# A low-rank layer's gate products between projections, and constant products at nine waits of TensorE

### What is the reference?

```python
x = _layernorm(x + part(x, ...), axis=-1)
```

```python
logits = (x_flat @ Wr.T + br) / TEMPERATURE
probs = jax.nn.softmax(logits, axis=-1)
expert_idx = jnp.argmax(probs, axis=-1)
expert_weight = jnp.max(probs, axis=-1)
h = jnp.einsum('nd,erd->ner', x_flat, A)      # 8 experts of rank 64
y = jnp.einsum('ner,eor->neo', h, B) * SCALING
sel = jnp.take_along_axis(y, expert_idx[:, None, None], axis=1)[:, 0, :]
out_flat = sel * expert_weight[:, None]
```

### Which lines change?

Three things are changed: the order of steps in part 8, the count of products at two places that had some, and new calls of `keep_busy` at seven places.

```diff
@@ def l2_ffn
         yield "gates", c, 1
-        for m in range(4):
-            yield "proj", c.ap, m, 1
-        for h in range(2):
-            yield "gate_turn", c, h
-            for m in range(4):
-                yield "masks", c, m, h
+        yield "proj", c.ap, 0, 1
+        yield "gate_turn", c, 0
+        for m in range(3):
+            yield "proj", c.ap, m + 1, 1
+            yield "masks", c, m, 0
+        yield "masks", c, 3, 0
+        yield "gate_turn", c, 1
         first, tail = self.norms(c)
-        yield from self.projection(c.o, ([], first))
+        yield from self.projection(c.o, ([("masks", c, m, 1) for m in range(4)], first))
         return tail
@@ def norm_centre
         if h == 1 and c.n in (4, 5, 7, 10):
-            self.keep_busy(4)
+            self.keep_busy(9 if c.n == 5 else 4)
@@ def norm_scale
         if c.n in (4, 7, 10):
-            self.keep_busy(4)
+            self.keep_busy(7 if (c.n, h) == (4, 1) else 4)
@@ def scores
+        if c.n == 3 and b == 0:
+            self.keep_busy(5)
@@ def spread
+        if (m, h) == (0, 0):
+            self.keep_busy(3)
@@ def fglu
+        if (f, h) == (0, 0):
+            self.keep_busy(4)
@@ def efold
+        if p == 0:
+            self.keep_busy(2)
@@ def fold
+        if p < 2 and p + half < 2:
+            self.keep_busy(3 + 2 * p)
@@ def combine
         if b == 0:
+            if c.n == 5:
+                self.keep_busy(5)
             self.wait_ge(self.at("given", c.n, c.NT - 1))
             self.keep_busy(18 if c.n == 11 else 6)
```

### What does the profiler show before the change?

One profiled execution on the slowest core, in us unless ns is written; L12 is line 12 of the kernel. 1 busy time (PEld: TensorE's weight loads), 2 busy tenths in 40 slices (PEclk: granted clock), 3 DMA queues, 4 the chain that ended last, 5 costly groups with the idle time before them and its releaser, 6 DMA issues.

```text
span 3094.4 us, 37343 instructions
## 1 busy us (share of the span) xinstructions
PE 2879.3 (93%) x14562; PEld 1807.5 (58%) x14562; DVE 1385.0 (45%) x2755; ACT 1006.8 (33%) x2950; POOL 555.0 (18%) x518
## 2 busy tenths in 40 slices
PE   8999989999999999999998999999999888888888
PEld 4555555555666565687554455555545556666666
DVE  4410464403745556410457767665467661111115
ACT  2210362101733333322262322332144633333331
POOL 0000020000200000143023222110000216656640
PEclk9999999999899999999999999999999989999998
DMA  4101111100011110485200011011001027754456
GB/s 171 38 31 48 55 55 68 50 17 0 24 40 48 36 50 29 141 314 188 67 23 21 14 34 36 26 45 41 21 28 52 22 84 253 250 190 152 133 165 158
DMA packets 66675, 249.09 MB, mean 80 GB/s; under 512 B 26554, under 2 KB 28602, under 8 KB 53764
## 3 DMA queue, kind: packets, MB, share of 16 engines
q1 hardware_dynamic: 31776, 177.88, 17.1%
q0 software_dynamic: 31344, 65.30, 6.3%
q10 hardware_dynamic: 3380, 3.53, 0.4%
HBM read 274.53 MB, written 42.13 MB: 102 GB/s over the span
## 4 chain that ended last, share of the span: by engine, by line
PE 76%; DVE 10%; ACT 7%; another core or an unknown queue 2%; DMA 2%; issue 1%; POOL 0%; SPq 0%; ACTq 0%; POOLq 0%; DVEq 0%
PE P L1029 31%; PE P L1033 12%; PE P L1415 10%; PE P L1301 4%; PE P L1039 4%; PE P L1283 4%; ACT A L1562 4%; PE P L1041 1%; ACT A L1475 1%; DMA W<-outputs 1%; PE P L1274 1%; DVE A L2056 1%; DVE A L2054 1%; DVE A L2055 1%; PE P L1264 1%
## 5 line engine op out<-in xcount | busy, mean ns | idle before, releaser
L1029 PE MATMUL P<-A,W 128*128 128x400 f32 x1680 | 610.1, 503 | 5.4 <-DVE A L1980 2.9
L1029 PEld LDWEIGHTS P<-A,W 128*128 128x128 f32 x1680 | 317.4, 191 | 245.1 <-issue 7.0
L1475 ACT ACTIVATE A<-P 128x400 f32<-128x400 f32 (+6 forms) x535 | 278.9, 535 | 549.9 <-PE P L1301 170.8
L1029 PE MATMUL P<-X,W 128*128 128x400 f32 x816 | 304.8, 510 | 11.3 <-DMA W<-weights 8.5
L2328 DVE TENSOR_TENSOR A<-P,A 128x128 f32<-128x128 f32 (+1 forms) x141 | 44.8, 318 | 553.9 <-ACT A L1728 498.5
L2389 POOL TENSOR_TENSOR A<-A,small 100x1600 f32<-100x1600 f32 x32 | 91.6, 2863 | 1068.4 <-DVE small L1920 1068.4
L1029 PEld LDWEIGHTS P<-X,W 128*128 128x128 f32 x816 | 154.5, 193 | 129.1 <-issue 15.7
L1562 ACT ACTIVATE A<-A,small 100x100 f32<-100x100 f32 (+1 forms) x640 | 227.4, 365 | 2.2 <-DVE small L1915 2.2
L1039 PE MATMUL P<-C,A 128*128 128x128 f32 (+5 forms) x1511 | 212.5, 263 | 16.1 <-DVE A L1960 4.9
L1039 PEld LDWEIGHTS P<-C,A 128*128 128x128 f32 (+5 forms) x1511 | 171.3, 143 | 64.9 <-issue 39.9
L1033 PE MATMUL P<-A,W 128*128 128x400 f32 x496 | 207.0, 499 | 0.0
(11 more groups left out here) (287 smaller groups left out, 4394.9 us busy)
## 6 DMA issues: line engine op xcount, KB each, us to landing
W<-weights SPq DMA_DIRECT2D x60, 1024.0 KB, 4.8
A<-experts SPq DMA_DIRECT2D x16, 1536.0 KB
W<-experts SPq DMA_DIRECT2D x28, 768.0 KB
KT<-experts SPq DMA_DIRECT2D x15, 768.0 KB
W<-weights SPq DMA_DIRECT2D x17, 640.0 KB, 3.9
A<-experts SPq DMA_DIRECT2D x14, 768.0 KB
A<-outputs SPq DMA_DIRECT2D x12, 768.0 KB
W<-outputs SPq DMA_DIRECT2D x8, 768.0 KB
```

What stands on the lines that cost most here:

```text
L1029: self.e.matmul(out, a, b, start=i == 0, stop=False)
L1475: self.e.activation(out, in_, ACT.Copy).then_inc(*self.of(*item))
```

### How long did it take before?

| | |
|---|---|
| measured time, median of 3 runs | 3107.21 us (3099.11 to 3118.73) |
| the profiled execution's own time | 3096.22 us |
| its span | 3094.4 us |
| TensorE matmul busy | 2879.3 us (93%) |
| VectorE, ScalarE, GpSimd busy | 45%, 33%, 18% |
| mean granted TensorE clock | 0.969 |
| share of TensorE in the chain that ended last | 76% |

### What was expected?

The prediction took TensorE, busy 93% of the span, to bound the kernel, losing time in short waits and at half clock behind some. About 14.5 us gained less 6.5 lost made 8 net: 3099 us, range 3085 to 3114.

### Did it help?

Run time stayed within half a per cent, up by 0.19%.

| | before | after |
|---|---|---|
| median of 42 runs each | 3107.97 us (3098.76 to 3118.73) | 3113.69 us (3105.27 to 3122.27) |
| ratio, after to before | | 1.0019, 95% interval 1.0012 to 1.0025 |
| span of the profiled execution | 3094.4 us | 3108.6 us |
| mean granted clock | 0.969 | 0.969 |

The change makes the kernel 5.9 us slower (0.0019 of 3108; 3.7 to 7.8 by the interval). I had forecast 8 us less. The two profiled executions lie 14.2 us apart, more than twice the timed difference: that of before was 12 us under its kernel's median. So lengths from one trace are taken here only where other traces show them too.

The account below looks back on a forecast made before the run.

Parts of the forecast that it names:

- strongest rival: Added products delay VectorE and GpSimd, their chain shifts, the clock falls elsewhere: 3114 us; no chance of its own given.
- the remaining places promise 2 to 3 us: Added constant products at the places not listed singly fill waits and keep the clock up: 2 to 3 us gained.
- Combining in part 5: Idle time and slowed products ahead of combining promise 2 us, but a transfer ends the next wait: 0 to 1 gained.
- The reordering of the low-rank layer: Part 8: masks put between projections find their operand ready, of near 6 us lost there: 5 us gained.
- Costs in places without a wait: Added products cost time where no wait can be filled, at the second mean and first two rotated folds: 6.5 us lost.
- The five more products at the second mean of part 5: Four such products took 2.85 us with no wait behind them; five more there: 3.4 us lost.
- The folds: Rotated folds, part 7: three and five products at the first two lose some 3 us; the third gains 2 us.
- Efold in part 4: Second cross attention's fold, clock 0.50 after a 1.93 us wait: about 3.5 us gained there, 1 to 2 behind it.

### Why was the prediction wrong?

The forecast was 3099 us, 8 us less; the kernel took 3113.7, slower by the ratio 1.0019. It had summed 14.5 us gained and 6.5 lost. Its strongest rival had named 3114 us, because the chain through VectorE and GpSimd would shift and the clock fall elsewhere. That the number fits is in part luck: a fall of the clock in one new place was seen, but most of the loss has another mechanism.

**The main cause: 28 of the 38 added constant products went to places where on balance they cost time, since most of them fill no wait or make a later one worse.** With them taken out again, and the reordering and the other ten left, the kernel took 3100.5 us, 0.0037 or 11.5 us less than with the whole change and 5.6 us less than before. Put alone into the kernel before, 23 of them made it 13.4 us slower (ratio 1.0043, 1.0027 to 1.0059) and the other five 9.3 us (1.003, 1.0012 to 1.0049). Rearranging TensorE's work did no harm in itself.

**Where it failed first: "the remaining places promise 2 to 3 us".** I counted the waits of 2.68 and 2.92 us ahead of the first Hadamard product of the activations (`spread`) and the first gated product of part 2 as fillable, since TensorE was idle there. But TensorE waited for a PSUM bank. The wait's releaser was a copy of VectorE out of PSUM, four of 2.47 us together, and a constant product writes to PSUM as well: `keep_busy` takes the next bank of the same rotation, so it waited for the same copy and started when the real work could have. The waits were 2.68 and 2.92 us (2.93 once) in all eight traces, with the products and without. The price of these seven products in the traces was 5.8 to 6.7 us: seven times 0.67 us is 4.7, the rest is clock. The Trainium skill, page "Perfetto Trace Analysis", section "Optimization Strategy", tells to identify the semaphore that a gap waits for and who updates it; the wait row had that name, and I read only its length.

**Combining in part 5: counted as a gain of 0 to 1 us, it was a loss of 7 us in the trace.** Before, TensorE idled 4.28 us, so its six products behind the wait ran partly at half clock, took 5.99 us, and reached nearly to the arrival of the data; 2.19 us of idle time were left and the clock was full again. With five more products ahead, the first wait shrank to 0.92 us and the six ran at full clock in 4.30 us. But the data still came from memory at its own time: from the start of the last product ahead of the two waits to the first combining product it was 13.5 us before and 13.3 after. So the idle time ahead of the combining grew to 3.71 us. The clock fell to 0.50 (1.2 GHz) just behind that and stayed there through most of the 40 products of combining, which took 16.79 us for 9.42. Three traces with the five products had 16.7 to 17.4 us and five without had 9.4 to 9.7. I had seen that a transfer ends the next wait, but took it as a ceiling on the gain and did not ask what the longer idle time would do to the clock behind it. How large the timed loss is stays less sure: adding the five products cost 9.3 us (3.7 to 15), taking them from the whole change gave back only about 1, and that interval reaches 7. In the trace with them taken away the whole stretch, combining included, came down by 4.7 us and not by 7.

**The reordering of the low-rank layer: 5 us forecast, 1 us measured.** The mechanism was right: the waits ahead of the masks went, and the slow masks with them. Three terms were left out. A product with 8-row operands between products with 128-row ones costs more than its own 0.67 us: its successor starts 0.87 us after it, the projection behind it takes 2.12 us instead of 2.01 to its last products, and it starts 0.76 us instead of 0.67 after the projection ahead. That is 0.4 us for each of seven, up to 2.8 us; that the change of shape is the reason is a reading of these rows and was not tested apart. TensorE also ran into a new wait of 0.82 us for VectorE's product of h with the last mask. And the clock fell once there after all: the first projection of the output took 3.95 us, 1.8 more than its 2.18, where 4.05 us had been taken before. Before, the masks had come four in a row, 2.85 us to the next start against 2.69 for four at 0.67, so they paid the extra only once a group.

**Costs in places without a wait: right in size.** The five more products at the second mean of part 5 were forecast at 3.4 us: the next work started 6.04 us after the first of nine, against 2.69 with four, 3.35 more. The folds (three, five and three products at the first, second and third) were put at 3 us lost at the first two and 2 us gained at the third. The first cost some 1.8 us, and together with the mean 5.1 us. At the second and third the products mostly fell into waits for GpSimd, of which the last shrank from 5.06 to 3.05 us. The third fold started 1.2 us later after the first than before, and 0.9 us came back behind it (fold 3.70 us for 4.27, and the next products at full clock). So the length from the first fold to the fourth hardly grew (54.8 us before, 55.0 after): the 2 us forecast for the third did not come.

**Efold in part 4: right.** Two products in a wait of 1.93 us for ScalarE, which hands over an operand and not a bank, left 0.53 us of wait, the clock stayed full, and efold took 3.76 us for 7.06. From the products ahead of the wait (L1227 before, L1234 after) to the second projection behind it, the stretch is 4.9 us shorter (11.1 us for 16.0); the forecast was 4.5 to 5.5. That is most of what the reordering and the other ten products bring together. The first scores of part 3 were a harmless case: five products reduced a wait of 3.56 us to 0.21, and the scores started 5.74 us after the start of the products ahead, before and after. The clock had not fallen there before either, so there was nothing to gain. The three more products at the last variance of part 4 took the place of a wait of 2.71 us, and from the start of the constant products to the next projection it was 14.3 us before and 14.7 after: no gain in this pair of traces.

**What stays open.** The stretches of the two traces add up: 6.7 (part 2), -4.9 (efold), 7.1 (combining), 5.1 (mean and first fold), -1.0 (part 8) and 1.2 elsewhere are the 14.2 us between the spans. The timed difference is 5.9. Traces differ where the kernels don't: up to the combining of part 5, the kernel with only the five products there has the same instructions as the kernel before, and its trace was 6.9 us longer by then (1466.88 against 1459.94 us at the same product). The trace of before was a fast one, 12 us under its median. The timed parts don't add up either: the reordering and ten products measured 5.6 us less, 23 products 13.4 more and five products 9.3 more, each against before, which makes 17 us more, and the whole change measured 5.9. The gap is 11 us, and the intervals, added in quadrature, reach some 9 us to either side: the parts may cost less together than apart, but no run shows where. What each single place costs in time, and not in the trace, stays open with it.

### What carries over to other kernels?

Before filling a wait of TensorE with products that nobody reads, look at what ends it, and at whether the clock falls behind it. Here a wait for an operand of another engine could be filled over, and that paid only where the clock had fallen behind it (4.9 us at efold, nothing at the scores). A wait for a PSUM bank of the same rotation could not be filled. Ahead of a transfer's arrival the filler only moved the idle time to its other side. Where two waits stand in a row, ask what a filled first one does to the second. Before threading small products between large ones to avoid a wait, price each one there, here 0.4 us on top of the 0.67 us of the product.

### What was unexpected of the hardware?

- Half clock can outlast its idle gap by far. In combining, after 3.71 us of idle time, the granted clock was 0.50 in rows whose matmul busy time is 5.00 of 5.00 us; of the six windows of 5 us from 1475 us on, four had 0.50 and the two at the ends 0.63 and 0.64. It rose again from 1500 us on, where the mean and constant products of 128x400 stood. A wait of 3.56 us ahead of the scores of part 3 had left it at 1.00. The Trainium skill, page "TensorE: Matmul & The Clock Gate", section "Part 1: The HAM clock gate", says that "the default state is throttled, and activity releases the throttle". The fall behind the 3.71 us of idle time agrees with it. That busy rows of 100x100 products stayed at half clock for so long, that sentence alone doesn't foretell.
- An 8-row product of 400 columns between 128-row ones added 0.4 us beyond its own 0.67 us (0.87 - 0.67, 2.12 - 2.01 and 0.76 - 0.67).
- A slowed filler can be the better one: six products at partly half clock covered 5.99 us of a transfer and left 2.19 us idle, and the same six at full clock covered 4.30 and left 3.71.
